# A selective scan whose entry is reordered, with one product in nine moved from ScalarE to GpSimd

**Trace summary.** The page is one execution under the profiler, slowest core; times in us unless marked ns, Lnnn a source line. Parts: engine busy times, 40 slices in busy tenths (PEclk is TensorE's granted clock), DMA queues, the critical chain, the costliest instruction groups (busy, mean ns, idle before and its releaser), DMA issues. The chain is left out here.

```text
span 605.4 us, 7053 instructions; the slowest of 8 cores (588.3 to 605.4 us)
## 1 busy us (share of the span) xinstructions
PE 466.1 (77%) x2236; PEld 187.9 (31%) x2236; DVE 454.9 (75%) x523; ACT 383.4 (63%) x774; POOL 259.4 (43%) x243
## 2 busy tenths in 40 slices
PE   1394579999999999987758536787768869887576
PEld 1242012222222222215334313443334435443333
DVE  5954977787777888338674337879999999999566
ACT  1122036667767787970526479999999999985033
POOL 4722010000210210002610257878887899997261
PEclk9986558888888999998799568979989699999669
DMA  8116756203022000000000450334320320000002
GB/s 223 39 48 185 201 132 134 69 6 70 8 69 57 16 22 13 13 14 0 0 1 16 103 110 21 67 88 73 88 74 14 87 74 14 2 2 0 0 1 69
DMA packets 30948, 33.63 MB, mean 56 GB/s; under 512 B 8240, under 2 KB 21360, under 8 KB 30912
## 3 DMA queue, kind: packets, MB, share of 16 engines
q1 hardware_dynamic: 30912, 33.19, 22.7%
HBM read 23.04 MB, written 7.24 MB: 50 GB/s over the span
## 5 line engine op out<-in xcount | busy, mean ns | idle before, releaser
L600 ACT ACTIVATE attn_probs<-attn_p 128x512 f32<-128x512 f32 x256 | 133.1, 621 | 75.4 <-PE attn_p L690 53.2
L514 DVE TENSOR_REDUCE attn_maxima<-attn_p 128x1 f32<-128x1024 f32 x128 | 150.0, 1218 | 39.3 <-PE attn_p L678 38.7
L1107 POOL TENSOR_TENSOR scan_hc<-scan_h,scan_cq 128x512 f32<-128x512 f32 x96 | 121.5, 1276 | 25.1 <-DVE scan_h L1164 23.7
L1465 PE MATMUL scan_in<-const_ident,scan_inT 128*128 128x128 f32 x512 | 89.7, 307 | 54.7 <-DVE scan_h L1164 39.2
L1317 ACT ACTIVATE scan_decay<-scan_dtq,const_a 128x512 f32<-128x512 f32 x128 | 92.4, 723 | 11.3 <-DVE scan_h L1164 9.1
L1465 PEld LDWEIGHTS scan_in<-const_ident,scan_inT 128*128 128x128 f32 x512 | 62.4, 155 | 116.0 <-DVE scan_h L1164 73.7
L1164 DVE TENSOR_TENSOR_SCAN scan_h<-scan_decay,scan_in 128x512 f32<-128x512 f32 x64 | 75.3, 1207 | 15.4 <-ACT scan_decay L1317 12.1
L1305 ACT ACTIVATE scan_inT<-scan_dtxT,scan_bT 128x256 f32<-128x256 f32 (+1 forms) x180 | 76.8, 461 | 1.8 <-PE scan_in L1465 1.6
L1164 DVE TENSOR_TENSOR_SCAN scan_h<-scan_decay,scan_carry,scan_in 128x512 f32<-128x512 f32 x64 | 77.8, 1263 | 0.0
L704 PE MATMUL attn_p<-attn_probs,attn_v 128*32 128x512 f32 x512 | 75.3, 663 | 0.9 <-ACT attn_probs L600 0.8
L676 PE MATMUL attn_p<-attn_k,attn_q_lo 64*128 64x512 bf16 x128 | 58.3, 457 | 17.6 <-DVE attn_maxima L514 11.1
(11 more groups left out here) (182 smaller groups left out, 624.5 us busy)
## 6 DMA issues: line engine op xcount, KB each, us to landing
scan_dtq<-dt_rows SPq DMA_DIRECT2D x28, 256.0 KB, 5.7
qk_parts<-attn_parts SPq DMA_DIRECT2D x16, 256.0 KB
attn_q_lo<-qk_parts SPq DMA_DIRECT2D x24, 128.0 KB, 3.4
attn_q_hi<-qk_parts SPq DMA_DIRECT2D x24, 128.0 KB, 4.3
attn_k<-qk_parts SPq DMA_DIRECT2D x24, 128.0 KB, 5.8
scan_cq<-c_rows SPq DMA_DIRECT2D x8, 256.0 KB, 7.2
dt_rows<-scan_dt SPq DMA_DIRECT2D x7, 256.0 KB, 2.0
const_x<-x SPq DMA_DIRECT2D x2, 512.0 KB, 6.4
```

Of the source, the lines that this page charges most:

```text
L514: nc.vector.tensor_reduce(maxima[i][:, c:c + 1], psM[m % 2][:, :], AX.X, ALU.max, negate=True)\
L600: nc.scalar.activation(probs[s % 2][:, h, :], psT[BANK[GH * s + h]], ACT.Exp, scale=SCALE)\
L1107: nc.gpsimd.tensor_tensor(hc[n % NHC][:, :], h[:, n % NH, :], cq[:, quad_of(n), span_of(chunk_of(n))], ALU.mult).then_inc(pool_weighed, 1)
L1465: tr = nc.tensor.transpose(bank(psI, n % NI)[:, t * P:(t + 1) * P], inT[:, m % 2, t, member, :, :].rearrange("p s c -> p (s c)"), const.id ...
```

**Starting point.**

| what | us |
|---|---|
| time, median of 3 runs (606.79 to 609.61) | 607.36 |
| profiled execution, its own time | 607.17 |
| its span, slowest core (588.3 to 605.4 over the cores) | 605.4 |
| busy in the span: PE, DVE, ACT, POOL | 466.1, 454.9, 383.4, 259.4 |
| first scan step starts | 341.3 |
| VectorE idle before scan step 2 | 12.05 |
| ScalarE idle before its first copy of C, for C's spread | 10.41 |
| scan steps in all, VectorE (64 and 64) | 75.3 and 77.8 |

**Computes.**

```python
def step(h, inp):
    x_t, dt, B_t, C_t = inp
    h = exp(dt[:, :, None] * A) * h + dt[:, :, None] * B_t[:, None, :] * x_t[:, :, None]
    return h, einsum('bds,bs->bd', h, C_t) + D * x_t
xc = silu(conv(x @ x_proj_w.T) + conv_b)            # 512 channels
B, C = x @ B_proj_w.T, x @ C_proj_w.T               # 16 states each
delta = softplus(x @ dt_proj_w.T + dt_proj_b)       # dt
y = selective_scan(xc, delta, -exp(A_log), B, C, D) @ out_proj_w.T
```

**Patch.**

- Products with B: ScalarE makes 8 of 16 and GpSimd 8. For the first quarter of states (m = 0) ScalarE makes 4, GpSimd 4 in one instruction, VectorE 8 in two.
- dt * x of the first two blocks is made by VectorE, that of the others still by GpSimd.
- The B projection comes ahead of C's on TensorE and in the staging. Block 0's softplus is finished before B and C are staged, block 1's is split around the first products, and its sigmoid comes ahead of the first decays.
- dt's block 0 goes through DRAM like the others. The queue's order is: dt 0 stored, C stored, dt 0 spread, C spread, dt 1 stored, dt 1 spread, and so on.
- The first copy of C on ScalarE comes in step 0 and not ahead of block 1's turned tile.

```diff
-    ACT_SCALES = tuple((t, s) for t in range(HT - 1) for s in range(QS) if (t, s) < (HT - 2, 1))
-    POOL_SCALES = ((HT - 2, 1), (HT - 1, 0))
+    ACT_SCALES = tuple((t, s) for t in range(2) for s in range(QS))
+    POOL_SCALES = ((2, 0), (3, 0))
+
+    FIRST_ACT, FIRST_POOL, FIRST_DVE = tuple((0, s) for s in range(QS)), ((1, 0),), ((2, 0), (3, 0))
...
+            def store_c(half):
+
+                cols = slice(half * HALF, (half + 1) * HALF)
+                sp.wait_ge(bc_staged, 2 * half + 2)
+                sp.dma_start(c_rows[:, cols], c_stage[NS:BC, cols]).then_inc(c_stored, 16)
+
...
+            def store_dt(i):
+
+                d, cols = block_of(i), span_of(i // 2)
+                sp.wait_ge(dt_ready, i + 1)
+                sp.dma_start(dt_rows[d * P:(d + 1) * P, cols], dt[:, i % 4, :]).then_inc(dt_stored, 16)
+
             def spread_dt(i):
...
-                sp.wait_ge(dt_ready, i + 1)
-                if i == 0:
-                    for g in range(4):
-                        for s in range(QS):
-                            sp.dma_start(dtq[s * GC:(s + 1) * GC, first + g, :], dt[g * GC:(g + 1) * GC, 0, :])\
-                                .then_inc(dt_first[g], 16)
-                    return
...
+            store_dt(0)
+            store_c(0)
             spread_dt(0)
             spread_c(0)
             for i in range(1, 4):
+                store_dt(i)
                 spread_dt(i)
+            store_c(1)
             spread_c(1)
...
             pool.wait_ge(norm.transposed, 2 * CB)
             for b in range(2):
-                times(b)
-                for item in POOL_SCALES:
-                    scale(0, b, item, item == POOL_SCALES[0])
+                for item in FIRST_POOL:
+                    scale(0, b, item, True)
...
+            def times(i):
+                dve.wait_ge(xc_ready, i + 1)
+                dve.wait_ge(dt_ready, i + 1)
+                nc.vector.tensor_tensor(dtx[:, i % 2, :], dt[:, i % 4, :], xc[:, block_of(i), span_of(0)], ALU.mult)\
+                    .then_inc(dtx_ready, 1)
+
+            def scale_first(b):
+                cols, shape = slice(4 * b, 4 * b + 4), [P, 4, QS, GC]
+                dve.wait_ge(dtxT_ready, b + 1)
+                dve.wait_ge(bc_staged, 1)
+                for t, _ in FIRST_DVE:
+                    terms = dtxT[:, 0, t, cols, :].unsqueeze(2).to_broadcast(shape)
+                    weights = bT[:, t, 0:QS].unsqueeze(1).unsqueeze(3).to_broadcast(shape)
+                    nc.vector.tensor_tensor(inT[:, 0, t, cols, :, :], terms, weights, ALU.mult).then_inc(dve_scaled, 1)
...
             for i in range(2):
                 for n in range(PAD):
                     tap(i, n)
+                if i == 1:
+                    scale_first(0)
                 sum_dt(i)
                 gate(i)
+                times(i)
             for n in range(STEPS):
                 recur(n)
+                if n == 1:
+                    scale_first(1)
...
-            for part in range(2):
+            for part in range(4):
                 softplus(0, part)
             turned_back(1, 0)
-            stage_bc(0)
-            for part in range(2, 4):
-                softplus(0, part)
             for part in range(3):
                 sigmoid(0, part)
+            stage_bc(0)
             tap0(1)
-            for part in range(4):
+            for part in range(2):
                 softplus(1, part)
             act.wait_ge(norm.transposed, 2 * CB)
             keep_turned(0)
-            for item in ACT_SCALES:
-                scale(0, 0, item, item == ACT_SCALES[0])
+            for item in FIRST_ACT:
+                scale(0, 0, item, item == FIRST_ACT[0])
+            for part in range(2, 4):
+                softplus(1, part)
+            for part in range(3):
+                sigmoid(1, part)
             for n in range(ND - 1):
                 decay(n)
-            for part in range(3):
-                sigmoid(1, part)
-            copy_c(0)
             keep_turned(1)
-            for item in ACT_SCALES:
-                scale(0, 1, item, item == ACT_SCALES[0])
+            for item in FIRST_ACT:
+                scale(0, 1, item, item == FIRST_ACT[0])
...
+                if n == 0:
+                    copy_c(0)
```

More of the change, by code:

```diff
@@ L965, in pieces, with scale_count @@
         return ((0, slice(0, 4)), (1, slice(4, GU))) if m % QUADS == 0 else ((None, slice(0, GU)),)
-    def scale_count(m, b, each):
-        before = sum(each * len(pieces(o)) for o in range(m))
+    def scale_count(m, b, each, first):
+        if m == 0:
+            return first * (b + 1)
+        before = 2 * first + sum(each * len(pieces(o)) for o in range(1, m))
         return before + each * (1 if b is None else b + 1)
+    act_count = lambda m, b: scale_count(m, b, len(ACT_SCALES), len(FIRST_ACT))
+    pool_scales = lambda m, b: scale_count(m, b, len(POOL_SCALES), len(FIRST_POOL))
     def scales_at(n, items):
@@ L1021, in selective_scan @@
         dt_stored = st.sem("dt_stored")
-        dt_first = [st.sem(f"dt_first{g}") for g in range(4)]
+        dve_scaled = st.sem("dve_scaled")
         dt_loaded = [st.sem(f"dt_loaded{i}") for i in range(4)]
@@ L1032, in _ @@
         def _(sp):
+            def store_c(half):
+                cols = slice(half * HALF, (half + 1) * HALF)
+                sp.wait_ge(bc_staged, 2 * half + 2)
+                sp.dma_start(c_rows[:, cols], c_stage[NS:BC, cols]).then_inc(c_stored, 16)
             def spread_c(half):
                 cols = slice(half * HALF, (half + 1) * HALF)
-                sp.wait_ge(bc_staged, 2 * half + 1)
-                sp.dma_start(c_rows[:, cols], c_stage[NS:BC, cols]).then_inc(c_stored, 16)
                 sp.wait_ge(c_stored, 16 * (half + 1))
@@ L1047, in spread_dt @@
                 first = k % 2 * GU + i % 2 * 4
-                sp.wait_ge(dt_ready, i + 1)
-                if i == 0:
-                    for g in range(4):
-                        for s in range(QS):
-                            sp.dma_start(dtq[s * GC:(s + 1) * GC, first + g, :], dt[g * GC:(g + 1) * GC, 0, :])\
-                                .then_inc(dt_first[g], 16)
-                    return
                 rows = slice(d * P, (d + 1) * P)
-                sp.dma_start(dt_rows[rows, cols], dt[:, i % 4, :]).then_inc(dt_stored, 16)
-                sp.wait_ge(dt_stored, 16 * i)
+                sp.wait_ge(dt_stored, 16 * (i + 1))
                 if k >= 2:
@@ L1093, in scale @@
                     pool.wait_ge(dtxT_ready, 2 * k + (2 if b is None else b + 1))
-                    pool.wait_ge(bc_staged, 2 * (k // 2) + 2)
+                    pool.wait_ge(bc_staged, 2 * (k // 2) + 1)
                     if m >= 2:
@@ L1280, in stage_bc @@
             def stage_bc(half):
-                act.wait_ge(bc_product, half + 1)
+                act.wait_ge(bc_product, 2 * half + 1)
                 cols = slice(half * HALF, (half + 1) * HALF)
-                nc.scalar.activation(c_stage[:, cols], c_bank(half)[0:BC, :], ACT.Copy).then_inc(bc_staged, 1)
                 nc.scalar.activation(bT[:, half * HT:(half + 1) * HT, :], b_bank(half).rearrange("p (t s) -> p t s", s=NS),
                                      ACT.Copy).then_inc(bc_staged, 1)
+                act.wait_ge(bc_product, 2 * half + 2)
+                nc.scalar.activation(c_stage[:, cols], c_bank(half)[0:BC, :], ACT.Copy).then_inc(bc_staged, 1)
             def keep_turned(i):
@@ L1291, in keep_turned @@
                 if k >= 2:
-                    act.wait_ge(pool_scaled, scale_count(QUADS * (k - 1) - 1, None, len(POOL_SCALES)))
+                    act.wait_ge(pool_scaled, pool_scales(QUADS * (k - 1) - 1, None))
                 nc.scalar.activation(dtxT[:, k % 2, :, 4 * b:4 * b + 4, :],
@@ L1301, in scale @@
                     act.wait_ge(dtxT_ready, 2 * k + (2 if b is None else b + 1))
-                    act.wait_ge(bc_staged, 2 * (k // 2) + 2)
+                    act.wait_ge(bc_staged, 2 * (k // 2) + 1)
                     if m >= 2:
@@ L1309, in decay @@
                 i, member = 2 * chunk_of(n) + member_of(n) // 4, member_of(n)
[L1310 to L1313, removed]
+                if quad_of(n) == 0 and member % 4 == 0:
+                    act.wait_ge(dt_loaded[i % 4], 16 * QS * (i // 4 + 1))
                 if n >= ND:
@@ L1403, in project_x @@
                     if i == 4:
-                        pe.wait_ge(bc_staged, 3)
+                        pe.wait_ge(bc_staged, 4)
                     elif i >= 2:
@@ L1416, in project_dt @@
                     if i == 4:
-                        pe.wait_ge(bc_staged, 4)
+                        pe.wait_ge(bc_staged, 3)
                     elif i >= 2:
@@ L1423, in project_dt, with project_b @@
                     mm.then_inc(dt_product, 1)
-            def project_c(half):
+            def project_b(half):
                 if half == 1:
                     normed(1)
```

(19 more changed lines are left out.)

**Forecast.** The prediction took DMA order to bound the scan's entry and a full ScalarE the steady scan, with VectorE next. It summed 607.4 - 6 (entry) - 3 (steady scan) = 598.4 us, predicting 598 us, range 591 to 603.

**After the run.** The kernel now needs 3.1% less time.

The changed kernel took 592.75 us (median of 4 runs, 588.85 to 607.62) beside 608.49 us for the kernel before (4 runs, 606.79 to 613.35). The ratio of the comparable runs is 0.9694, interval 0.9594 to 0.9794: faster. That interval compares runs in which different cores had a lowered TensorE clock, which the rest of this document takes apart. A core is called held back here when its granted clock stood at 0.81 for 90 us or more in all.

A forecast was written before the change was run, and what follows sets the result against it.

The forecast's parts named there:

- the base of the sum: Whole kernel: the 607.4 us from which the forecast subtracted 6 us for the scan's entry and 3 us for the steady scan.
- The entry: Start of the scan: DMA order sets when step 4 can run; the new order brings it 6 us earlier.
- the queue would start 3 us earlier: Scan's entry: dt summed before the sigmoid and C staged, so the DMA queue starts about 3 us earlier.
- a new wait for that block: Scan's entry: step 2 comes some 13 us earlier, step 4 only 6; most turns into waiting for dt's second block.
- One product in nine off ScalarE: Steady scan until near 500 us: ScalarE saves 0.507 us in each of some 13 pieces, about 6, counted as 4.
- 1 us for GpSimd: Steady scan: GpSimd takes over 0.47 us a piece and reaches its limit at 500 us; charged 1 us, 3 net.

The follow-up runs named there:

- second trace of the changed kernel: The changed kernel run again without an edit, beside new runs of the kernel before: 606.42 us against 614.61, ratio 0.987.

**Why the prediction was right in its parts and wrong in its size.**

**Main cause.** The change makes the kernel 1.2 to 1.3% faster where cores are held back in both kernels, and not 2.6 or 3.1%. A core is called held back when its granted TensorE clock stood at 0.81 for 90 us or more in all. On two chips where that happened in both kernels the change took 8.2 us (614.61 to 606.42) and 7.2 us (614.88 to 607.72) off. The scan's own stretch, from its first statistics to step 127, median over the cores, went from 248.5 us to 241.4, 243.2 and 242.5 in three traces. Putting all core spans of these comparisons together by their mean granted clock gives:

| mean granted clock of the core | before, median span (count) | changed, median span (count) |
|---|---|---|
| 0.81 to 0.83 | 612.7 (32) | 604.9 (41) |
| 0.85 to 0.87 | 599.2 (63) | 595.8 (54) |
| 0.885 to 0.91 | 589.5 (66) | 581.5 (32) |

In the outer classes the change gives 7.8 and 8.0 us. The middle class, with 3.4, is mixed: it holds cores that were held back ahead of the scan, such as cores 2 and 3 of the kernel before (0.856 and 0.852), and cores that were held back within it, such as cores 0 and 1 of the changed kernel (0.860 both).

The rest of the 15.7 us in the first comparison is the code ahead of the scan, the same in both: in the traced run of the kernel before cores 2 and 3 had a granted clock of 0.81 to 0.83 from 100 to 200 us and entered the scan at 310.9 and 312.8 us, the others, at 1.00, at 296.5 to 298.9. In the changed kernel's traced run all entered it at 294.8 to 300.7. From the slowest core of the one to the slowest core of the other, 12.1 of 15.3 us are gained ahead of the scan and 2.9 in it. For the other runs of the kernel before in that comparison (606.79 to 613.35 us) the times of the single cores are not known; that they too had cores held back is argued from their times, as that kernel took 592.03 to 595.50 us in ten runs without a core far behind on another chip. The one of the changed kernel's four runs that had four cores at 0.815 to 0.824 took 607.62 us.

**The step that failed: the base of the sum.** The forecast took 607.4 us and subtracted what the scan would save, 9 us. That base was the time of two cores some 15 us late, and the forecast took it that the same would happen in the runs after. The spans of the cores, 588.3 to 605.4 with the clocks beside them, were in the profile. They called for two cases, near 598 with cores held back and near 582 without (590.5 - 9), and the range of 591 to 603 held the first alone. The changed kernel's three runs without a core that far behind took 588.85 to 593.6 us, above the second case, as the slowest core of the traced one was itself held back at 0.81 in the scan and lost 3.2 us between steps 26 and 29. The measured median, 592.75, lies in the range by luck: the fall of 15.7 us is far more than the 9.4 forecast, and by the ratio of the comparable runs, 0.9694, the 607.4 us become 588.8, below the range.

**The entry, forecast at 6 us: right in size and in its path.** The forecast followed dt's second block, which step 4 is the first to read: the queue would start 3 us earlier, the block's store would still drain behind C's spread, and step 4 would come 6 us earlier. Counted from the stage's start, medians over the cores before and in the first trace of the changed kernel, the queue started at 18.3 and 15.2 us, the block's store landed at 39.0 and 32.5, and the decay of step 4 ran at 46.4 and 40.1. Step 4 itself came 4.6 to 6.3 us earlier in three traces, and step 2 came 10.7 to 11.5 earlier where 13 were forecast. The forecast that the gain of step 2 would turn into a new wait for that block was right: ScalarE waited 5.37 us for it on core 0, as its store lay 8.6 us behind C's megabyte. With three quarters of C's spread moved behind that block, its store took 2.0 us and step 4 came another 1.5 to 3.1 us earlier, which shows the cause. The Trainium skill, "DMA: Bandwidth & Descriptors", section "Queues, rings and completion order", has each ring taken in order; the 8.6 and 2.0 us agree. One size in between was off: dt's first block was forecast to land 24.2 us after the start (337 less 312.8), and landed at 26.6, as its spread took 8.6 us and not 7.3, with C's spread issued before it was done.

Both parts of the change have a share. With the old queue under the engines' new work step 4 began 45.7 us after the stage's start, with the new queue under the old work 46.9, against 49.4 before: 3.7 us and 2.5 us. The first goes with the earlier start of the queue, 15.1 us there, where with the new queue alone it stayed at 18.4. Which of the reordering and the products on VectorE brought it was not tried.

**One product in nine off ScalarE, forecast at 4 us less 1 us for GpSimd: the net of 3 was about right.** With the split of the products put back to 9 for ScalarE and 7 for GpSimd the scan's stretch was 3.0 us longer, with 1.5 of it between steps 64 and 96. The two terms are not separated. Steps 96 to 127, where VectorE is full, took 43.6 us in every kernel, with GpSimd 31.77 us busy in 32 at 488 us, so there GpSimd sat at its edge and cost nothing; what its added work cost before step 96 no run shows.

**What the forecast left out: steps 26 to 29.** They took 6.0 us before and 8.6 in all three traces of the changed kernel, 10.2 to 10.5 on the slowest cores. The change also turned round the second half's projections there, B ahead of C. B needs ScalarE's copy of block 3, so TensorE stood 0.99 us, then ran B's sixteen matmuls of 16 columns, and on core 3 C's four and the sums behind them then ran at a granted clock of 0.50 (1.2 GHz), C's last at 1.06 us for one. With C put first again the stretch took 6.0 us at a clock of 1.00 on seven of eight cores. On another chip the kernel with C first had 6.0 us at 1.00 on two cores and 7.1 to 7.9 on six that were held back at 0.81 in the scan's first half, where the changed kernel had 6.9 us at 1.00 and 8.5 to 10.5 where the clock fell. So 0.9 us is the order at equal clock. The other 1.7 are the fall of the clock to 0.50 within the stretch, and it too comes with the order: it lasted over 3 us on 17 of 24 cores with B first and on none of 32 with C first, six against none of eight on the chip that ran both. By how much the whole kernel gains from C first is not settled (605.31 and 607.72 us, ranges overlapping).

**Left open.** No chip gave runs of both kernels without held-back cores. The nearest are 592.03 to 595.50 us for the kernel before and 588.0 and 587.6 for the changed kernel with C first, on one chip: 1.1%. The changed kernel's own three runs without a core far behind, 588.85, 591.9 and 593.6 us, come from another chip and lie 0.4% below the kernel before there by their medians. Why a pair of cores is held back in one execution and not in the next no run shows, nor whether the change makes it likelier within the scan: cores 0 and 1 of the changed kernel's first trace were, and none of the kernel before's.

**What to carry to other kernels.**

Read the spans and clocks of all cores before taking the time of before as a base: if two cores stand 15 us apart from six with the same code, forecast both cases, and compare kernels by the stretch that was changed, counted from its own start. In a serial queue, follow the block that the step behind the first ones needs; the gain of the first steps is only kept if that block moves as well. When an order is turned round in one place, look for the other places that the same helper serves: here the entry's order was copied to the middle of the scan, where it uncovered a wait.

**What the runs showed of the hardware.**

- From 100 to 200 us TensorE was full, and some cores had a granted clock of 0.81 to 0.83 there, which lengthened the stretch ahead of the scan by 12 to 16 us. It did not take whole dies: in the kernel before cores 2 and 3 had it while cores 0 and 1 did not; in the second trace of the changed kernel cores 4 to 7 had it. From 200 to 250 us core 3 was back at 1.00. The Trainium skill, "TensorE: Matmul & The Clock Gate", section "Seeing it yourself", describes a limiter that takes a whole die to 13/16 of the clock while dense matmuls last. The level (0.81) and the return to 1.00 agree with these traces; the extent does not, as two of a die's four cores were spared, and the measurement decides.
- The same level of 0.81 came within the scan, where TensorE was not full: on core 0 of the changed kernel it was busy 16.62 of 22 us at 394 us. The scan's stretch took 244.9 us there in the median of six such cores of the changed kernel, and 241.2 in that of the eighteen others.
- One short stretch of the changed kernel, steps 26 to 29 with 38 matmul records, took 6.9, about 8.6, 9.3 and 10.2 to 10.5 us as the granted clock of the stretch was 1.00, 0.80, 0.70 and 0.61 to 0.67. VectorE was busy for only 4.01 of 10.20 us on core 3, as it waited for TensorE's transposes.
- Four transfers of 256 KB took 1.74 and 1.72 us to issue on core 3 of the kernel before. On core 0 of the changed kernel dt's first block took 3.71, C 4.43 and dt's second block 1.73 us. The cause of the longer ones stays open.
